# Decoder layer on one core: in the projection, one matmul of the decays' sums becomes a subtraction, and the keys' last product moves to GpSimd

**Profiler page.** How to read it: one execution, slowest core, us unless ns; L and a number is a source line. 1 busy time by engine, 2 the same in 40 slices (tenths; PEclk the granted TensorE clock), 3 DMA queues, 4 the chain that set the end, 5 groups by cost and what they waited for, 6 DMA issues and landing times. The chain is left out here.

```text
span 3352.8 us, 56268 instructions
## 1 busy us (share of the span) xinstructions
PE 3030.1 (90%) x16590; PEld 1687.5 (50%) x16591; DVE 2328.7 (69%) x4582; ACT 976.8 (29%) x2134; POOL 1951.9 (58%) x1967
## 2 busy tenths in 40 slices
PE   7999968999999999999969999999959999999991
PEld 6888842333333333333336666666636666666661
DVE  5888868888888888888759999999842322223226
ACT  5788840000000000000036566566511111111111
POOL 4666669889988998898834555655522222222220
PEclk9999989999999999999979999999979999999996
DMA  3555551221122112211123333333322223222226
GB/s 115 182 171 170 181 173 48 58 65 50 50 58 70 50 50 58 64 50 50 35 85 118 97 106 116 112 103 96 95 80 46 46 44 46 45 45 46 44 46 208
DMA packets 310644, 282.68 MB, mean 84 GB/s; under 512 B 72513, under 2 KB 292161, under 8 KB 310593
## 3 DMA queue, kind: packets, MB, share of 16 engines
q1 hardware_dynamic: 263104, 222.13, 22.8%
q0 software_dynamic: 25728, 34.75, 6.0%
q10 hardware_dynamic: 21760, 25.17, 2.2%
HBM read 153.64 MB, written 128.33 MB: 84 GB/s over the span
## 5 line engine op out<-in xcount | busy, mean ns | idle before, releaser
L896 PE MATMUL sc_state<-sc_z,nident 64*64 64x512 f32 x2040 | 546.7, 604 | 91.5 <-POOL sc_z L840 72.6
L840 POOL TENSOR_TENSOR sc_z<-sc_u,sc_coef 128x512 f32<-128x512 f32 x510 | 539.3, 1057 | 127.0 <-DVE sc_u L881 127.0
L896 PE MATMUL sc_state<-sc_x,ident 64*64 64x512 f32 x2048 | 553.0, 610 | 30.4 <-POOL sc_x L819 21.1
L1819 POOL DMA_INDIRECT x_d<-e_y,e_to x136 | 212.2, 1560 | 598.3 <-ACT e_y L1800 576.4
L819 POOL TENSOR_TENSOR sc_x<-sc_kv 128x512 f32<-128x512 f32 x512 | 541.4, 1058 | 13.1 <-DMA sc_kv<-coef_d 13.1
L896 PE MATMUL sc_o_p<-sc_r_prod,ident 64*64 64x512 f32 x2048 | 524.8, 589 | 0.8 <-issue 0.8
L874 DVE TENSOR_TENSOR sc_prod<-sc_state,sc_coef 128x512 f32<-128x512 f32 x510 | 352.1, 690 | 212.5 <-PE sc_state L896 202.1
L1834 DVE COPY e_h_t<-e_ht_p 128x512 f32<-128x512 f32 x136 | 94.1, 692 | 418.4 <-PE e_ht_p L1765 418.4
L966 ACT COPY sc_o<-sc_o_p 128x256 f32<-128x256 f32 x64 | 20.7, 375 | 1203.7 <-PE sc_o_p L896 1203.7
L896 PEld LDWEIGHTS sc_state<-sc_z,nident 64*64 64x64 f32 x2040 | 124.5, 131 | 488.7 <-issue 488.1
L858 DVE TENSOR_TENSOR sc_r_prod<-sc_state,sc_coef 128x512 f32<-128x512 f32 x512 | 348.5, 681 | 1.7 <-PE sc_state L896 1.7
(11 more groups left out here) (245 smaller groups left out, 5352.1 us busy)
## 6 DMA issues: line engine op xcount, KB each, us to landing
coef_d<-coef SPq DMA_DIRECT2D x64, 768.0 KB, 4.5
sc_coef<-coef_d SPq DMA_DIRECT2D x32, 1024.0 KB, 5.6
e_x<-xs_d SPq DMA_DIRECT2D x136, 128.0 KB, 2.0
sc_kv<-coef_d SPq DMA_DIRECT2D x64, 256.0 KB, 6.5
bg_in<-bg_d SPq DMA_DIRECT2D x32, 512.0 KB, 3.8
m_send_row<-x_d SPq DMA_DIRECT2D x64, 256.0 KB, 3.0
x_in<-in_x_dram SPq DMA_DIRECT2D x32, 256.0 KB, 5.2
bg_d<-gate SPq DMA_DIRECT2D x64, 128.0 KB, 1.7
```

What stands on the lines that cost most here:

```text
L840: pool.tensor_tensor(wide(z[:, h]), by_i(u[:, :, h]), by_j(coef[:, slot(r, B_)]), ALU.mult).then_inc(z_ok[h], 1)
L896: last = pe.matmul(dst[to * HP:(to + 1) * HP], weights[rows, row * HP:(row + 1) * HP], src[rows], start=start, stop=stop, skip_group_check ...
L1819: pool.indirect_dma_start(x2_d, bass.IndirectOffsetOnAxis(to[:, m, 0:1], 0), y[:, s], None, compute_op=ALU.add).then_inc(added, 16)
```

**Starting point.**

| what | value |
|---|---|
| time, median of 3 | 3354.11 us (3351.69 to 3355.86) |
| the profiled execution: its own time, its span | 3354.76 us, 3352.8 us |
| busy over the span: TensorE, VectorE, ScalarE, GpSimd | 90%, 69%, 29%, 58% |
| stage of the projection | about the first 460 us of the span |
| ScalarE's idle time ahead of its copy of the key, 60 to 460 us | 66.1 us, ended by the store of coefficients |
| mean of one 128x256 product in that stretch: VectorE (`coef<-coef,u`), GpSimd (`rr<-coef,rk_row`) | 418 ns, 732 ns |

**Task.**

```python
r = xr @ W_r
log_w = -softplus(-(tanh(xw @ w_lora_a) @ w_lora_b + w_lora_bias)) - 0.5
k = xk @ W_k
a = sigmoid(xa @ a_lora_a @ a_lora_b + a_lora_bias)
kk = k * k_k;  kk = kk / norm(kk)          # per head
k = k * (1.0 + (a - 1.0) * k_a)
# recurrence over t, state S:
sa = S @ (-kk)
S = S * exp(log_w) + outer(sa, kk * a) + outer(v, k)
o = S @ r
bonus = sum(r * k * r_k) * v
```

**Modification.** Per tile, the sum without the token itself is no longer a matmul with a second `cum` matrix: VectorE subtracts `lw` from the other sum and writes `e12_p[t][:, 1]` (`before`, placed ahead of `mix`). A column `later`, 0 for the first token of each block of 8 and 1 for the others, is worked out once and used as the scale of that half's exponential, which is now an instruction of its own. ScalarE copies the raw key into a new buffer `k_raw` instead of into `coef`, so its wait for the store of `coef` moves behind the exponentials. The product of the raw key with `u` goes from VectorE to GpSimd.

```diff
-        cum = [sb(f"cum{i}", [P, P]) for i in range(3)]
+        cum = [sb(f"cum{i}", [P, P]) for i in range(2)]
+        later = sb("later", [P, 1])
+        k_raw = sb("k_raw", [P, 2, TT, C])
@@ TensorE, decays
-                        last = pe.matmul(ew_p[:, t], cum[2][:], lw[:, t], start=True, stop=True)
+                        last = pe.matmul(ew_p[:, t], cum[1][:], lw[:, t], start=True, stop=True)
                     last.then_inc(lcw, 1)
                     for t in range(TT):
-                        for n in range(2):
-                            last = pe.matmul(e12_p[t][:, n], cum[n][:], lw[:, t], start=True, stop=True)
-                        last.then_inc(lc, 1)
+                        pe.matmul(e12_p[t][:, 0], cum[0][:], lw[:, t], start=True, stop=True).then_inc(lc, 1)
@@ ScalarE, logs, exps, leave_key, rows
-                    wait(act, lc, b * TT)
+                    wait(act, e2_ok, b * TT)
...
-                        act.wait_ge(lc, b * TT + t + 1)
+                        act.wait_ge(e2_ok, b * TT + t + 1)
...
-                        act.activation(e12_p[t][:], e12_p[t][:], ACT.Exp).then_inc(exp_ok, 1)
+                        act.activation(e12_p[t][:, 0], e12_p[t][:, 0], ACT.Exp)
+                        act.activation(e12_p[t][:, 1], e12_p[t][:, 1], ACT.Exp, scale=later[:, 0:1]).then_inc(exp_ok, 1)
...
-                    act.copy(coef[:, s, t, :, K_], hq(kg_p[:, 0])).then_inc(k_cp, 1)
+                    act.copy(k_raw[:, s, t], kg_p[:, 0]).then_inc(k_cp, 1)
...
                     if cur:
-                        act.wait_ge(stored[s], (i + 1) * 32)
-                        wait(act, rr_ok, (b - 1) * TT)
+                        wait(act, k_ok, (b - 1) * TT)
                         leave_key(b, s, 0)
                     if prev:
                         exps(b - 1, 1 - s)
                     if cur:
+                        act.wait_ge(stored[s], (i + 1) * 32)
+                        wait(act, rr_ok, (b - 1) * TT)
                         leave_receptance_value(b, s, 0)
@@ VectorE, before the loop
+                dve.tensor_reduce(later[:], ident[:].rearrange("p (n k) -> p n k", k=8)[:, :, 0], AX.X, ALU.add).then_inc(first_ok, 1)
+                dve.wait_ge(first_ok, 1)
+                dve.tensor_scalar(later[:], later[:], -1.0, 1.0, ALU.mult, ALU.add).then_inc(prep, 1)
@@ VectorE, the new function, keys, rows
+                def before(b):
+                    for t in range(TT):
+                        dve.wait_ge(lc, b * TT + t + 1)
+                        dve.tensor_tensor(e12_p[t][:, 1], e12_p[t][:, 0], lw[:, t], ALU.subtract).then_inc(e2_ok, 1)
...
-                    for t in range(TT):
-                        n = b * TT + t + 1
-                        dve.wait_ge(u_ok, n)
-                        dve.wait_ge(k_cp, n)
-                        dve.tensor_tensor(coef[:, s, t, :, K_], coef[:, s, t, :, K_], hq(u[:, t]), ALU.mult).then_inc(k_ok, 1)
...
                         key_gate(b, s, 0)
+                    if prev:
+                        before(b - 1)
                     if more:
                         mix(b + 1, 1 - s)
@@ GpSimd, scaled (between the products rr<-coef,rk_row and rr<-rr,coef)
+                    for t in range(TT):
+                        pool.wait_ge(u_ok, n[t])
+                        pool.wait_ge(k_cp, n[t])
+                        pool.tensor_tensor(coef[:, s, t, :, K_], hq(k_raw[:, s, t]), hq(u[:, t]), ALU.mult).then_inc(k_ok, 1)
```

More of the change, by code:

```diff
@@ L41 @@
 EXP_HALF = 0.6065306597126334
-CUMS = 21
+CUMS = 13
 RW = C + 2
@@ L202, in project @@
         w_ok, ei_ok, lcw = sem("p_w_ok"), sem("p_ei_ok"), sem("p_lcw")
+        e2_ok, first_ok = sem("p_e2_ok"), sem("p_first")
         SS_UP = 2.0 ** 20
@@ L498, in _ @@
                         dve.tensor_scalar(w_lora[:, 0, c, col], lora_raw[:, c, col], omx[:, n, c:c + 1], None, ALU.mult)
-                        last = dve.tensor_scalar(w_lora[:, 1, c, col], lora_raw[:, c, col], mix_w[:, n, c:c + 1], None, ALU.mult)
-                last.then_inc(prep, 1)
+                        dve.tensor_scalar(w_lora[:, 1, c, col], lora_raw[:, c, col], mix_w[:, n, c:c + 1], None, ALU.mult)
+                dve.tensor_reduce(later[:], ident[:].rearrange("p (n k) -> p n k", k=8)[:, :, 0], AX.X, ALU.add).then_inc(first_ok, 1)
+                dve.wait_ge(first_ok, 1)
+                dve.tensor_scalar(later[:], later[:], -1.0, 1.0, ALU.mult, ALU.add).then_inc(prep, 1)
                 def mix(b, s):
@@ L620, in set_to @@
                     pool.wait_ge(cum_ok, count[0])
-                for n in range(2):
+                for n in range(1):
                     set_to(cum[n][:], 1.0)
@@ L631, in _ @@
                     pool.wait_ge(cum_ok, count[0])
-                set_to(cum[1][:].rearrange("p (n k) -> p n k", k=8)[:, :, 0:1], 0.0)
-                set_to(cum[2][:], 0.0)
+                set_to(cum[1][:], 0.0)
                 set_to(cum_m[:], 1.0)
@@ L637, in _ @@
                 for k, dst, base, cm, pattern in ((0, 0, 3, -1, [[8, P // 8]]), (7, 7, -4, 1, [[-8, P // 8]])):
-                    keep(cum[2][:].rearrange("p (n k) -> p n k", k=8)[:, :, dst],
+                    keep(cum[1][:].rearrange("p (n k) -> p n k", k=8)[:, :, dst],
                          cum_m[:].rearrange("p (n k) -> p n k", k=8)[:, :, k], pattern, base, cm)
```

**Effect.** Change in run time: -0.34%.

The kernel after takes 3342.85 us (median of 8 executions, 3339.43 to 3347.22), the kernel before on the same chip 3354.09 us: a ratio of 0.9966 (95% interval 0.9955 to 0.9976), 11.2 us less. The profiled execution after took 3340.39 us with a span of 3338.6 us.

The account below looks back on a forecast made before the run. Bound in the projection: TensorE at 13.38 us a batch before, a three-engine ring through subtraction and mixing after, its terms summing to about 13.2 us. About 0.2 us saved per batch, 6 us in 32, gave 3348 us, range 3333 to 3360.

Parts of the forecast that it names:

- TensorE sets the pace and its list becomes 12.52 us: Projection: TensorE, busy 396.44 of 400 us, takes 13.38 us a batch; with two sum products left, 12.52 us alone.
- The gain is not 28 us, because the subtraction ahead of the mixing closes a ring of about 13.2 us: Projection: of 28 us in 32 batches not all comes, as VectorE's subtraction before mixing closes a three-engine ring, about 13.2 us.
- the totals: TensorE's remaining products for the sums, entered about 0.2 us after the first logarithm's end and estimated at 0.86 us.
- The size, 6 us: Projection: a gain of about 0.2 us per batch, 6 us in 32 batches.
- The terms as printed: Parts of one projection batch, from the first logarithm's end to the next: 0.2, 0.86, 0.7, 0.8, 3.8, 3.5, 3.4 us.
- the last part of VectorE's list up to ScalarE's copy of the second tile's key: Projection: rates, receptances, removals, second key and gate, up to ScalarE's copy of that key, put at 3.5 us.
- The other moves weigh less: Projection: VectorE swaps two products for two subtractions, ScalarE's key copy skips the store wait, GpSimd has 1.5 us room per batch.
- The rival: GpSimd's product delays the bonus sums and so VectorE's row: Projection: keys' product on GpSimd delays the sums heading VectorE's row; ring 13.6 us, kernel 3361 us; chance of slower 0.17.

**Why the prediction was nearly right, and what it missed.**

The main cause: before, two chains were of the same length, about 13.4 us a batch, and the change removes 0.86 us from the one and moves the wait for the store out of the other, behind the exponentials. TensorE's list was full (380.00 of 380 us in the middle of the projection), and the ring store of coefficients, ScalarE's copy of the first tile's key, exponentials, VectorE's list, next store was as long. That ring in the timeline of the kernel before:

```profile
254.43 1.37 SPq L464 DMA_DIRECT2D coef_d<-coef  x2
...
260.79 0.37 ACT L380 COPY coef<-kg_p 128x256 f32<-128x256 f32 x1 [2.27 <-DMA coef_d<-coef]
...
267.14 0.75 DVE L544 TENSOR_TENSOR coef<-coef,u 128x256 f32<-128x256 f32 x2
...
267.85 1.13 SPq L464 DMA_DIRECT2D coef_d<-coef  x2
```

From store to store 13.42 us here. What limits the kernel after is a third chain, 13.02 us a batch, which the subtraction closes: subtraction and mixing on VectorE, the rest of VectorE's list to the second gate, ScalarE's copy of the second tile's key, its tanh and the copy behind it (`th`), TensorE's matmuls up to the sum that is subtracted from. Taking the matmuls away alone gave 3364.99 us and moving the keys alone 3357.99 us, against 3359.16 us for the kernel before on that chip; with both, but the keys' product left on VectorE, it was 3347.47 us, and with the subtraction left out of the whole change 3329.32 us. So the removed matmul and the raw keys' buffer with the later wait make the gain, neither does without the other, and the ring through the subtraction keeps the rest of it away.

- *TensorE sets the pace and its list becomes 12.52 us.* The list is right: with the subtraction left out the batch took 12.52 us. But it was not alone in setting the pace before; the store's ring was as long.
- *The gain is not 28 us, because the subtraction ahead of the mixing closes a ring of about 13.2 us.* Right in mechanism, but for one link. The ring takes 13.02 us; the kernel with the subtraction left out gained 29.8 us, the kernel after 11.2 us, each against the kernel before on its chip. The forecast entered TensorE through the logarithms; in the trace after TensorE waits for `th` (7.2 us in 380) and not ahead of the totals (0.0). Both ways span the same time, so the sum does not suffer by it.
- *The size, 6 us.* The ring was put at 13.2 us, 0.2 us too long per batch, so the forecast gain was about half of the measured 11.2 us. The terms as printed add up to 13.26 us, by which the gain would have been 0.12 us a batch, about 4 us in all, so the rounding went in the forecast's favour. The other terms were off by 0.07 us or less each; the term that was too long is the last part of VectorE's list up to ScalarE's copy of the second tile's key: 3.5 us in the sum, 3.36 us in the trace after, where that copy follows VectorE's gate at once. Before, the gate ended at 266.15 + 0.41 = 266.56 us, but ScalarE was still at its sigmoids (265.68 us and 1.15 us from there), and the copy started at 266.74 us:

```profile
265.68 1.15 ACT L396 ACTIVATE wa<-za 128x512 f32<-128x512 f32 x2
...
266.15 0.41 DVE L562 TENSOR_TENSOR gate<-kg_p,bias_g 128x256 f32<-128x256 f32 x1
```

- *The other moves weigh less.* This step missed. The wait for the store was read as 2.3 us of idle ScalarE, without following what ran after it. It stood in a ring as long as TensorE's list: 6.4 us for the store, 2.4 us to the rates, 3.9 us to the keys' product, 0.7 us to the next store. With the old wait kept, the subtraction brought no gain and the batch took 13.6 us. That the change moved this wait too is what let the forecast come near; its sum did not ask for it, and that much is luck.
- *The rival: GpSimd's product delays the bonus sums and so VectorE's row.* The delay came, 27.3 us of waiting in 380 us, but it filled time that VectorE would have waited anyway: with the product back on VectorE the wait for the bonus products was zero, and the time 0.9964 of the kernel before as against 0.9966.

**What to carry to other kernels.**

As this case shows, an engine without holes can share the pace with a ring that is just as long: before work is taken from the full engine, follow each long wait of the others around once (store, copy, what runs behind the copy, the next store) and add it up. Work moved from the full engine to another should not stand between that engine's answer and the request that it serves next: here an operation of 0.8 us placed ahead of 3.1 us of mixing put the mixing into the ring, and gave back 0.5 of the 0.86 us saved per batch (13.02 us with it, 12.52 us without). Whether another place for the subtraction is better was not tried.

**What the runs showed of the hardware.**

The exponential whose scale comes from a column took 446 ns for 256 elements, the one beside it with a constant scale 368 ns, a difference of 78 ns. The Trainium skill, page "ScalarE: Activation LUTs", section "What ACT_TABLE_LOAD costs", puts each such pointer operand at about 93 ns; the measured difference is of that size and somewhat less. The two exponentials read and write halves of the same tile and differ otherwise in the scale alone. The rows are from the groups by line of the kernel after, in 60 to 440 us:

```profile
L353 ACT ACT_TABLE_LOAD x29 | 37.2, 1283 | 0.5
...
L377 ACT ACTIVATE e_p<-e_p,later 128x256 f32<-128x256 f32 x60 | 26.8, 446 | 0.0
...
L376 ACT ACTIVATE e_p<-e_p 128x256 f32<-128x256 f32 x59 | 21.7, 368 | 1.9
```

Between `th` and the logarithms, on the branch for which TensorE does not wait, ScalarE has a table load of 1283 ns in the trace. The Trainium skill, page "ScalarE: Activation LUTs", section "What ACT_TABLE_LOAD costs", states about 1283 ns, and the trace agrees.
